# Soft mixture of experts on one core: the norm's squares moved behind the fourth Gelu, the last product of kind A and its maximum behind the weighted sums

## The edit

On ScalarE the four squares of the norm (batch b + 3) stand behind the fourth Gelu of batch b, where they stood ahead of the first. On TensorE and on VectorE the fourth product of kind A of batch b + 1 and its maximum stand behind the weighted sums of batch b and their scaling, where they stood ahead of them. Semaphores and their counts stay.

```diff
@@ tensor
             if ahead:
                 look(b + 1, "A", 2)
-                look(b + 1, "A", 3)
             if here:
                 pe.wait_ge(self.prput, b + 1)
                 for c in range(NT):
...
                 ins.then_inc(self.out, 1)
+            if ahead:
+                look(b + 1, "A", 3)
             f = b + 2
@@ scalar
             guest(b, 1)
-            if norms:
-                a.wait_ge(self.normed, g + 1)
-                for c in range(NT):
-                    ins = a.e.activation(self.JG[:, c, :], self.XN[:, g % 2, c, :], ACT.Square,
-                                         accum_out=self.gns[:, c:c + 1])
-                ins.then_inc(self.sq, 1)
             if here:
                 up(b, 0)
                 up(b, 1)
...
             if here:
                 up(b, 2)
                 up(b, 3)
+            if norms:
+                a.wait_ge(self.normed, g + 1)
+                for c in range(NT):
+                    ins = a.e.activation(self.JG[:, c, :], self.XN[:, g % 2, c, :], ACT.Square,
+                                         accum_out=self.gns[:, c:c + 1])
+                ins.then_inc(self.sq, 1)
@@ vector
             root(self.gri, self.gns, 8, 11)
-            if ahead:
-                look(b + 1, "A", 3)
             if here:
                 v.wait_ge(self.exp, 8 * b + 8)
...
                 ins.then_inc(self.gput, 1)
+            if ahead:
+                look(b + 1, "A", 3)
```

## The program it belongs to

```python
xn = rms_norm(x, gamma_x); se = rms_norm(slot_embeds, gamma_slot)
logits = jnp.einsum('bsd,etd->bset', xn, se)
dispatch = jax.nn.softmax(logits, axis=1)
slots = jnp.einsum('bsd,bset->betd', xn, dispatch)
h = jax.nn.gelu(slots @ w1, approximate=False)
processed = h @ w2
combine = jax.nn.softmax(logits.reshape(b, s, e * t), axis=-1)
out = jnp.einsum('bnd,bsn->bsd', processed.reshape(b, e * t, d), combine)
```

## Baseline

| | |
|---|---|
| time, median of 3 runs | 2995.86 us (2991.87 to 2996.12) |
| time of the profiled execution | 2995.9 us, its span 2994.1 us |
| busy over the span | PE 93%, DVE 75%, ACT 60%, POOL 49% |
| mean granted TensorE clock | 0.978 |
| L1323, the squares | 64 of 297 ns, from 1586.7 to 1979.0 us |
| L1353, the copy to `e_xrt` | 16 of 587 ns, ScalarE idle before 14 of them for PE L104, 30.1 us in all |
| a maximum over 128x512 (L2000, L780) | 682 ns |

### Profiler output for the unedited kernel

One profiled execution on the slowest core, in us unless ns is written; L12 is line 12 of the kernel. 1 busy time (PEld: TensorE's weight loads), 2 busy tenths in 40 slices (PEclk: granted clock), 3 DMA queues, 4 the chain that ended last, 5 costly groups with the idle time before them and its releaser, 6 DMA issues.

```text
span 2994.1 us, 55793 instructions
## 1 busy us (share of the span) xinstructions
PE 2782.8 (93%) x20844; PEld 1509.8 (50%) x20844; DVE 2246.5 (75%) x4504; ACT 1797.8 (60%) x4753; POOL 1480.0 (49%) x1899
## 2 busy tenths in 40 slices
PE   5889999997987999998997999998999999999997
PEld 4745666664434666665443665664233333333332
DVE  6568899874778899885567666655888888888882
ACT  4237677664325677675334666652577777767776
POOL 5059898983339998995231111112244344344332
PEclk9999999999999999999998999999899999999999
DMA  6611111111001111111001101103433334243230
GB/s 157 173 64 26 39 26 38 27 26 48 1 8 26 26 26 39 26 27 37 25 1 43 56 29 43 36 12 94 121 100 112 92 109 116 80 119 109 81 84 16
DMA packets 165821, 173.55 MB, mean 58 GB/s; under 512 B 22123, under 2 KB 153365, under 8 KB 161045
## 3 DMA queue, kind: packets, MB, share of 16 engines
q1 hardware_dynamic: 159262, 166.86, 21.0%
q10 hardware_dynamic: 6288, 3.12, 0.4%
HBM read 85.27 MB, written 55.31 MB: 47 GB/s over the span
## 4 chain that ended last, share of the span: by engine, by line
PE 78%; DVE 8%; ACT 7%; issue 4%; POOL 3%; DMA 1%; POOLq 0%; SPq 0%; DVEq 0%; ACTq 0%
PE ps L1817 8%; PE ps L1807 8%; PE ps L104 7%; PE ps L1751 7%; PE ps L579 6%; PE ps L630 4%; PE ps L616 4%; PE ps L648 4%; PE ps L608 3%; PE ps L594 3%; PE ps L917 3%; PE ps L907 3%; PE ps L926 3%; PE ps L1150 2%; ACT l_pm L681 2%
## 5 line engine op out<-in xcount | busy, mean ns | idle before, releaser
L2000 DVE TENSOR_REDUCE h_mx<-ps 128x1 f32<-128x512 f32 x1024 | 647.9, 682 | 87.6 <-PE ps L1751 87.1
L1934 ACT ACTIVATE h_pt<-ps 128x512 f32<-128x512 f32 x1024 | 548.9, 601 | 203.3 <-PE ps L1807 201.8
L681 ACT ACTIVATE l_pm<-ps,l_nmx 128x128 f32<-128x128 f32 x1024 | 360.6, 379 | 204.9 <-DVE l_nmx L780 204.9
L1751 PE MATMUL ps<-h_ks,h_qs 75*128 75x512 bf16 x1024 | 396.0, 389 | 11.2 <-DVE h_mx L2000 5.2
L1807 PE MATMUL ps<-h_qs,h_ks 75*128 75x512 bf16 x1024 | 386.8, 383 | 2.9 <-ACT h_pt L1934 2.6
L555 POOL TENSOR_TENSOR l_t<-l_t 128x1024 f32<-128x1024 f32 x128 | 303.8, 2373 | 143.7 <-DVE l_t L745 143.7
L519 POOL TENSOR_TENSOR l_pm<-l_pm,l_rc 128x1024 f32<-128x1024 f32 x128 | 243.1, 1899 | 116.9 <-DVE l_rc L797 115.5
L1817 PE MATMUL ps<-h_pt,h_va 128*32 128x512 f32 x2048 | 272.4, 604 | 0.0
L579 PE MATMUL ps<-l_wq,R 128*128 128x512 f32 x512 | 244.6, 600 | 18.9 <-DVE l_t L745 17.0
L548 POOL TENSOR_TENSOR l_t<-l_t,l_inv 128x1024 f32<-128x1024 f32 x128 | 243.8, 1905 | 0.0
L1807 PEld LDWEIGHTS ps<-h_qs,h_ks 75*128 75x128 bf16 x1024 | 98.5, 97 | 283.2 <-ACT h_pt L1934 182.1
(11 more groups left out here) (214 smaller groups left out, 5763.7 us busy)
## 6 DMA issues: line engine op xcount, KB each, us to landing
qk_scratch<-h_part SPq DMA_DIRECT2D x96, 384.0 KB, 3.6
h_qs<-qk_scratch SPq DMA_DIRECT2D x16, 1152.0 KB
h_ks<-qk_scratch SPq DMA_DIRECT2D x16, 1152.0 KB
c_w<-in_taps SPq DMA_DIRECT2D x16, 1024.0 KB, 7.5
l_vs<-l_vt SPq DMA_DIRECT2D x32, 512.0 KB, 5.7
l_vs<-l_vt SPq DMA_DIRECT2D x32, 384.0 KB, 3.7
a_xin<-in_x SPq DMA_DIRECT2D x16, 256.0 KB, 5.4
s_scratch<-m_s SPq DMA_DIRECT2D x16, 256.0 KB, 3.2
```

The source lines that it names most:

```text
L681: ins = a.e.activation(self.PM[:, k, w8, :], ps[:, 4 + half, 128 * (w8 % 4):128 * (w8 % 4) + 128], ACT.Exp, bias=self.nmx[:, k, w8:w8 + 1] ...
L1751: pe.e.matmul(self.k.ps[:, at % 3, :], self.QS[k][:, h, 128 * qt:128 * qt + 128], self.KS[k][:, h, :], start=True, stop=True).then_inc(sel ...
L1934: a.e.activation(self.PT[:, key % 2, j, n, :], ps[:, 3 + at % 3, :], ACT.Exp, scale=1.0 / math.sqrt(8.0)).then_inc(self.exp, 1)
L2000: v.e.tensor_reduce(self.mx[:, b % 2, u:u + 1], self.k.ps[:, at % 3, :], AX, ALU.max, negate=True).then_inc(self.maxed, 1)
```

## On the chip

The kernel needs nearly the same time, 0.31% more.

The changed kernel takes 3003.58 us (median of 7 runs, 3002.12 to 3004.16), the kernel before 2992.15 us beside it (7 runs, 2991.08 to 2997.59). The ratio is 1.0031, with a 95% interval of 1.0021 to 1.0041: slower by about 9 us by the ratio, by 11.4 between the two medians.

A forecast was written before the change was run, and what follows sets the result against it. It took the chain through ScalarE and TensorE to the transposed-input copy to bound each 28.1 us steady batch. +4.8 over 13 batches, about +1.3 and +1.0 in two others, together +7 us, gave 3003 us, range 2995 to 3010.

The forecast's parts named there:

- the late squares: Between second product of kind A and L1247, 13 steady batches: squares off the chain, L1247 starts some 0.68 us earlier.
- product and maximum behind the weighted sums: From L1247 to the copy L1353, steady batches: the chain takes 10.9 us instead of 9.84, +1.05 a batch.
- Its net: Each of 13 steady batches: +1.05 - 0.68, about +0.37 us, +4.8 us in all.
- nobody waits for the late exponentials: Steady batches, kind A: Silu and exponentials come later, but with the last product moved this costs no wait; no size given.
- the batch without squares: The one batch with no squares: nothing gained ahead, about 1.3 us more.
- the one before the last: Last batch but one: late exponential holds the next batch's first copy on ScalarE, about 1.0 us more.
- The sum: All expert batches together: +4.8, about 1.3 and about 1.0, given as +7 us.
- The rival: Before the copy L1353: maximum and exponential fit ScalarE's waiting time, 9 us gained, 2987 us; chance of faster 0.08.
- the scaling on VectorE: After the weighted sums, ahead of the maximum: 1.04 us counted as a link of the 10.9 us chain.

## Looking back

### Why the prediction was right

The main cause of the slower time: in the changed kernel ScalarE reaches the copy of the transposed input, which lets TensorE begin the next batch, only after the exponential of a product that now stands behind the weighted sums. TensorE waits 1.46 us there in every steady batch, before the change 0.33. With that copy put ahead of the exponential, and all else as in the changed kernel, the wait is 0.33 us again, a batch takes 27.37 us and not 28.50, and the kernel is not slower than before but faster: 2986.56 against 2996.66 us, ratio 0.9966 (0.9953 to 0.9979). The order of exponential and copy is not new; it cost nothing as long as the product stood ahead of the weighted sums, for then ScalarE was idle for 2.14 us before the copy. The Trainium skill, "PSUM — Partial Sum Buffer", section "Engine vs sequencer instructions", says that ScalarE's and VectorE's queues are strict FIFO; the traces agree, the copy's data being there over a microsecond before ScalarE came to it.

Point by point:

- The prediction said that the late squares let the second product of the hidden layer (L1247) start 0.68 us earlier in 13 batches, and took this from the one batch that has no squares. The way from the second product of kind A to L1247 went from 4.11 to 3.43 us, the same 0.68.
- It said that product and maximum behind the weighted sums make the chain from L1247 to the copy 10.9 us long, where it was 9.84. Measured: 10.94. With this move alone, the squares in their old place, a batch takes 29.18 us, 1.08 more than before, about what the two chains differ by.
- Its net was +0.37 us a batch. Measured: 28.50 against 28.10, +0.40.
- It said that nobody waits for the late exponentials once the last product has moved. That held: in the changed kernel no product of kind A waits for one. With the squares alone moved TensorE waits 1.14 us for the first exponential, a batch takes 28.57 us, and the kernel is slower as well, ratio 1.0024 (1.0014 to 1.0034). So neither part of the change is a gain by itself.
- It put the batch without squares at +1.3 us and the one before the last at +1.0. Measured: +1.33 and +1.12.
- It had no term for the start of the stage, which lost 0.9 us (47.38 to 48.24 us from the addition to `g_x` to the copy in the step ahead of batch 0). In these steps there are no Gelus; the squares stand behind a copy that waits for TensorE (L1326) and delay Silu, whose GpSimd product starts 27.30 us after that addition and no longer 26.07. With product and maximum moved alone, at the same mean granted clock as in the changed kernel (0.72), the stretch took 47.48 us: the squares' place is what costs here. With the copy ahead of the exponential it took 47.34 us although the squares were as late, so this loss too comes in only with the copy behind the exponential.
- It had no term for the end of the stage either, which came out 2.1 us shorter. In the last batch TensorE sat idle for 3.96 us ahead of the first product of the attention (L1751), in the changed kernel for 1.90. The profile calls that wait issue; the program waits there for the loads of that product's operands. These 2.1 us can't be put down to the change: with only the maximum put ahead of the scaling, and all else as in the changed kernel, the wait was 3.85 us. What sets it is open.
- The sum was +7 us. The stage shows +6.6, without the doubtful end +8.7; the ratio stands for +9.3, the medians for +11.4. That 3003 us lies so near the measured 3003.58 is in part luck: the forecast was added to 2995.86 us, the median of three runs, and the kernel before then took 2992.15 beside the changed one. What bears the prediction out is the distance between copies, term by term.
- The rival was that maximum and exponential would fit into ScalarE's waiting time and leave the 0.68 us as a gain, with 2987 us. It is ruled out for this order of work. It is what happens with the copy ahead of the exponential, where a batch is 0.72 us shorter than before the change and the kernel takes 2986.56 us.
- One step was right in its sum and one-sided in its grounds: the scaling on VectorE was taken for a needed link of 1.04 us. With the maximum ahead of the scaling a batch is only 0.18 us shorter (28.32), since the product itself ends on TensorE at nearly the same time.

### What to carry to other kernels

An operation moved to where its own engine has room takes what hangs on it along: here a product moved late on TensorE held back its exponential on ScalarE, and with it the copy that stands right behind the exponential and that TensorE waits for. Before such a move, read on each engine what stands right behind the dependent operation, and whether it can go ahead; here that one exchange turned +0.3% into -0.3%. A stage with a steady period is best judged by that period in the trace, which shows 0.1 us where the times of whole runs scatter by 10 (the kernel before: 2990.59 to 3000.52 us).

### What the runs showed of the hardware

TensorE's clock dips in the earlier stages, and not in the same places in every run. From 720 to 740 us TensorE had this clock in the kernel before (columns: stretch, its length, busy time and count of each engine, granted clock, DMA share, GB/s):

```profile
720.00:730.00 10.00, 6.20 (x139) 5.39 (x140) 4.16 (x7) 5.60 (x21) 3.70 (x2) 1.00 0.01 2
730.00:740.00 10.00, 8.11 (x33) 3.44 (x29) 3.90 (x14) 2.44 (x4) 0.39 (x2) 1.00 0.26 84
```

and in the changed one, which is the same program up to there:

```profile
720.00:730.00 10.00, 6.97 (x113) 6.12 (x112) 3.96 (x8) 4.33 (x19) 3.79 (x2) 0.77 0.01 2
730.00:740.00 10.00, 8.45 (x43) 4.43 (x42) 0.94 (x2) 1.87 (x2) 0.00 (x0) 0.55 0.00 0
```

A mean of 0.55 is the lower level of 1.2 GHz for nearly all of the stretch; TensorE was busy for 6.97 of the 10 us in which it fell. The kernel before had such a dip from 1420 to 1440 us instead (0.91 and 0.58), the changed one had 1.00 there. Two profiled runs had neither of these two dips, the one with product and maximum moved alone and the one with the copy ahead of the exponential. They came to the experts 3.6 to 5.3 us sooner than the others (addition to `g_x` at 1576.90 and 1577.57, the others at 1581.13 to 1582.21), so a difference of whole spans can be off by as much. Other early stretches differ in clock too, so not all of this need be those two dips.

Squares right behind a Gelu, or right behind an exponential, ran without a table load between: in the changed kernel the last Gelu starts at 1817.88 and the first square at 1818.37, in the kernel before the exponential's sum is read at 1809.45 and the first square starts at 1809.55. Gelu, Silu and exponential each had one of 1.28 us. The Trainium skill, "ScalarE: Activation LUTs", section "What ACT_TABLE_LOAD costs", gives about 1283 ns for the load and 1380 ns of drain on top, 2.66 us in all. The load agrees; of the drain nothing shows here: with the squares alone moved, the load at 1824.89 begins as Silu ends, and the exponential starts at 1826.19, 1.30 us later.
